# One Trainium2 core, recurrent attention and FFN kernel: a new step plan for units 2 to 5

## The chip, the cores and the metric

The kernel runs on one core of a Trainium2 chip. The metric is device time of one execution in microseconds (us), the median of several runs. The engines are named as in the profile: PE (TensorE), ACT (ScalarE), DVE (VectorE), POOL (GpSimd) and SP (the engine that issues the DMAs). PEld is PE's weight load. Each engine works through its own list of instructions in order and waits on semaphores.

## The reference

The input x is 4 x 1024 x 128 in fp32. H is 16 heads of 8 channels.

```python
xn = _layernorm(x)
qkv = xn @ Wqkv.T + bqkv                       # q, k, v; 16 heads of 8
q, k = rms_norm(q, qn_w), rms_norm(k, kn_w)
attn = softmax(q @ k.T / sqrt(8))              # over 1024 keys, per head
s = (attn @ v) @ Wproj.T + bproj
h = silu(xn @ wg.T) * (xn @ wu.T)              # hidden 384, integer weights / 127
g = silu(h @ wd.T)
out = x + s * g
```

## The kernel before

The 4 x 1024 rows are cut into 8 units of 512 queries; two units share a batch and so its keys. A unit's attention runs in 32 steps: 4 quads of 4 heads, and in each quad 8 tiles of 128 keys. One step of the loop on PE (lines 845 to 856) issues, in this order:

- `weigh_v(n - 1)`: the 4 products of the step before with v (8 matmul records of line 840, into the bank `heads_o`). It waits until both exponentials of step n - 1 are done. At the first tile of a quad it also waits for `o_free`, that is until DVE has copied the last quad's `heads_o` out (`take_heads`, line 1223).
- `score_step(n + 1)`: the 4 score matmuls of the next step (line 823), into two of the three score bank pairs. It waits until the first exponential of step n is done.
- the pieces that the plan puts into step n (`piece_of`, line 655).

ACT computes two exponentials a step ("groups" 2n and 2n + 1, line 967, 128 x 1024 each), 64 in a unit. Between them stand three tanh of the gate (line 898) and one tanh of y (line 902) in each unit, at the groups that the plan names.

The pieces are everything else that PE has to do, 40 a unit, all through one PSUM bank, `misc`:

- `qkv`: q, k and v of the unit two further on, 4 tiles of 3 pieces (line 652, two matmul records each)
- `gate` and `up`: 3 columns each of 2 pieces (line 694, one record each)
- `proj`: the output product of the unit before, 4 pieces (line 700)
- `down`: 12 pieces (line 685, two records each)

A job is such a tile, column, proj or down. Since all share `misc`, the first piece of each job waits (semaphore `free`) until DVE has emptied the bank of the job before: `take_qkv` (lines 1138 and 1139), `ffn_job` (lines 1191 to 1201) or `join` (lines 1238 to 1249). DVE does this at the step in which the job's last piece stands, ahead of its other work of that step, but behind `take_heads`.

The rest of DVE's list is placed step by step by the plan's other arguments: `sums` (sums of squares), `rms` (the reciprocal root by Newton steps, in four parts), `q_turn` and `k_turn` (transposes of q and k in quarters, line 1088), `q_split` and `k_split` (high and low parts, lines 1118 and 1122), `x_stats`, `x_rsqrt`, `x_norm`, `x_turn` (layernorm of the unit three further on), and `x_parts` (high and low part of x for the next unit's gate and up). POOL squares each tile of qkv behind its copy (line 562), multiplies by the root when `rms` is through (line 572), and copies v (line 578). SP stores the split q and k in DRAM and loads them back as rows (lines 421 to 441): the keys of an odd-numbered unit go into the second half of `k_ring`, needed from step 4 of the even unit ahead of it.

Unit 0 has `FIRST_PLAN`, unit 1 `SECOND_PLAN`, units 2 to 5 `PREP_PLAN`, unit 6 `LAST_PLAN`, unit 7 `FINAL_PLAN`. `gate_tanhs` and `y_tanh` count groups: group 15 is the second exponential of step 7.

Of the kernel before, what the change touches and what calls it, by code (L numbers as in the profile page):

```python
# [67 lines left out]
PIECES = {"gate": 2, "up": 2, "kD": 1, "kT": 1, "qT": 1, "proj": T, "qkv": 3, "down": HC * T, "check": 1}  # L68


def spread(name, arg, counts, step):

    out, piece = [], 0
    for n, count in enumerate(counts):
        out += [(step + n, name, arg, piece + k) for k in range(count)]
        piece += count
    assert piece == PIECES[name]
    return out


def halves(name, step):

    return [(step + 2 * c + k, name, c, k) for c in range(HC) for k in range(2)]
# [4 lines left out]
    return [(step + c, name, c, k) for c in range(HC) for k in range(2)]  # L88


class Plan:

    def __init__(self, pieces, y_tanh, gate_tanhs, rms=(), sums=(), k_turn=(), k_split=None, q_turn=(), q_split=None,
# [16 lines left out]
QKV = [(0, "qkv", 0, 0), (1, "qkv", 0, 1), (1, "qkv", 0, 2)] + [  # L110
    (2 + 3 * (t - 1) + k, "qkv", t, k) for t in range(1, T) for k in range(3)]


def ffn_from(step):

    return (halves("gate", step)[:4] + [(step + 4, "gate", 2, 0), (step + 4, "gate", 2, 1)]
            + spread("proj", 0, (2, 2), step + 5) + halves("up", step + 7))
# [6 lines left out]
                  x_turn=(22, 23, 25, 26), x_parts=29)  # L124
SECOND_PLAN = Plan(QKV + [(11, "kT", 2, 0)] + ffn_from(12) + spread("down", 0, (2, 2, 1, 2, 2, 1, 2), 25),
                   3, (32, 35, 37), sums=((4, 0), (8, 1), (10, 2), (11, 3)), rms=(12, 14, 16, 18),
                   k_turn=(21, 22, 24, 25), k_split=26, q_turn=(9, 10, 12, 13), q_split=17,
                   x_stats=5, x_rsqrt=(6, 6, 6, 6), x_norm=27, x_turn=(28, 29, 30, 31), x_parts=30)
PREP_PLAN = Plan(QKV + ffn_from(11) + spread("down", 0, (2, 1, 2, 1, 2, 1, 2, 1), 24),
                 3, (30, 33, 35), sums=((4, 0), (8, 1), (10, 2), (11, 3)), rms=(12, 13, 14, 16),  # L130
                 k_turn=(18, 20, 21, 24), k_split=25, q_turn=(2, 3, 3, 5), q_split=6,
                 x_stats=9, x_rsqrt=(11, 11, 13, 13), x_norm=25, x_turn=(26, 27, 28, 29), x_parts=30)
LAST_PLAN = Plan(halves("gate", 0) + spread("proj", 0, (1, 1, 1, 1), 6) + halves("up", 10)
                 + spread("down", 0, (1,) * 12, 16), 3, (8, 12, 16), q_turn=(2, 3, 4, 5), q_split=7, x_parts=29)
FINAL_PLAN = Plan(halves("gate", 0) + spread("proj", 0, (1, 1, 1, 1), 6) + halves("up", 10)
# [21 lines left out]
def plan_of(i):  # L157

    if i >= UNITS - 2:
        return LAST_PLAN if i == UNITS - 2 else FINAL_PLAN  # L160
    return FIRST_PLAN if i == 0 else SECOND_PLAN if i == 1 else PREP_PLAN

# [1345 lines left out]
```

## Time and profile before

| | |
|---|---|
| median of 3 runs | 545.87 us (545.56 to 545.89) |
| the profiled execution | 544.42 us, of it the span 542.6 us |
| PE busy | 513.1 us, 95% |
| ACT busy | 505.4 us, 93% |
| DVE busy | 331.4 us, 61% |
| POOL busy | 61.0 us, 11% |
| costliest group | ACT probs L967, 512 exponentials, 481.5 us |
| next | PE heads_o L840, 273.6 us; PE scores L823, 130.1 us |
| chain that ended last | PE 39%, ACT 30%, issue 21%, DVE 7% |
| granted TensorE clock | 0.989 mean |

The page gives the shares, the chain names PE and ACT by turns. What a step costs is read best from the timeline of PE: `scores` L823 stands there once a step, so the distance between two of its starts is the length of a step, and what lies between them is what PE did in it.

### The profile page before, as it was taken

How to read it: one execution, taken by the hardware profiler on the slowest of the kernel's cores; microseconds unless marked ns; L12 is line 12 of the kernel's file. 1: busy time of each engine (PE TensorE's matmuls, PEld its weight loads, DVE VectorE, ACT ScalarE, POOL GpSimd, SP SyncE). 2: the span in 40 equal slices, each digit the busy share in tenths (PEclk: the TensorE clock that was granted, in tenths of full speed). 3: DMA queues.
4: the chain of work that ended last, by engine and by line, in shares of the span. 5: the costliest groups of instructions: out<-in, count | busy, mean ns of one | idle time of the engine just before them, and what ended most of it. 6: DMA issues, size and time to landing. Idle time of an engine off the chain costs nothing.

```text
span 542.6 us, 10244 instructions
## 1 busy us (share of the span) xinstructions
PE 513.1 (95%) x3658; PEld 179.8 (33%) x3658; DVE 331.4 (61%) x921; ACT 505.4 (93%) x573; POOL 61.0 (11%) x181
## 2 busy tenths in 40 slices
PE   8888999999999999999999999999999999899993
PEld 5422333333333333333233333333232233222321
DVE  5786864777767688667877688655736520315022
ACT  1789999999999999999999999999999999999991
POOL 4300001200401010011301010000400000000000
PEclk9989999999999999999999999999999999999996
DMA  8065300012452012030342212020241300000000
GB/s 232 7 218 192 116 21 2 21 70 87 137 194 78 21 40 98 21 118 1 92 143 72 85 40 98 22 108 10 59 176 60 116 21 21 21 0 21 1 2 22
DMA packets 27577, 38.78 MB, mean 71 GB/s; under 512 B 2434, under 2 KB 11523, under 8 KB 27523
## 3 DMA queue, kind: packets, MB, share of 16 engines
q1 hardware_dynamic: 25936, 36.97, 20.6%
q10 hardware_dynamic: 1586, 1.13, 0.7%
q8 instruction: 30, 0.49, 0.4%
q14 instruction: 25, 0.20, 0.1%
HBM read 19.21 MB, written 18.87 MB: 70 GB/s over the span
## 4 chain that ended last, share of the span: by engine, by line
PE 39%; ACT 30%; issue 21%; DVE 7%; DVEq 1%; ACTq 0%; DMA 0%
ACT probs L967 28%; PE heads_o L840 18%; PE scores L823 8%; PE misc L685 4%; PE misc L694 3%; PE misc L652 1%; PE scores L767 1%; PE misc L700 1%; DVE post_room L1244 1%; DVE full L1088 1%; ACT tanh_y L902 1%; DVE tanh_gate L1191 1%; DVE gate L1198 1%; DVE joined_x L1249 1%; DVE post_room L1238 1%
## 5 line engine op out<-in xcount | busy, mean ns | idle before, releaser
L967 ACT ACTIVATE probs<-scores 128x1024 f32<-128x1024 f32 x512 | 481.5, 1043 | 10.1 <-PE scores L823 5.9
L840 PE MATMUL heads_o<-probs,v_ring 128*32 128x512 f32 x2048 | 273.6, 606 | 8.3 <-ACT probs L967 5.6
L823 PE MATMUL scores<-q_ring,k_ring 32*128 32x512 f32 x1024 | 130.1, 497 | 5.8 <-ACT probs L967 4.8
L823 PEld LDWEIGHTS scores<-q_ring,k_ring 32*128 32x128 f32 x1024 | 49.2, 181 | 221.0 <-ACT probs L967 179.1
L840 PEld LDWEIGHTS heads_o<-probs,v_ring 128*32 128x32 f32 x2048 | 41.1, 108 | 56.8 <-ACT probs L967 29.3
L1223 DVE STREAM_TRANSPOSE heads_t<-heads_o 128x512 f32<-128x512 f32 x32 | 23.0, 717 | 55.1 <-PE heads_o L840 54.9
L685 PE MATMUL misc<-w_ffn,gate 128*128 128x128 f32 x192 | 40.0, 312 | 0.7 <-DVE gate L1198 0.7
L652 PE MATMUL misc<-wqkv,xT_ring 128*128 128x128 f32 (+1 forms) x146 | 33.9, 323 | 0.8 <-DVEq L1094 0.8
L578 POOL COPY v_ring<-v_all 128x32 f32<-128x32 f32 x128 | 24.9, 248 | 70.0 <-PE heads_o L840 60.8
L685 PEld LDWEIGHTS misc<-w_ffn,gate 128*128 128x128 f32 x192 | 26.6, 189 | 18.0 <-issue 16.9
L1088 DVE STREAM_TRANSPOSE full<-b_sq 32x128 f32<-32x128 f32 x96 | 29.0, 303 | 1.9 <-POOL b_sq L572 0.2
L1088 DVE STREAM_TRANSPOSE xT_ring<-g_all 32x128 f32<-32x128 f32 x96 | 29.0, 302 | 1.6
L1196 DVE TENSOR_SCALAR gate<-misc 128x512 f32<-128x512 f32 x24 | 16.6, 692 | 19.0 <-PE misc L694 18.6
L1198 DVE SCALAR_TENSOR_TENSOR gate<-tanh_gate,misc 128x512 f32<-128x512 f32 x24 | 16.5, 688 | 17.5 <-PE misc L694 16.8
L652 PEld LDWEIGHTS misc<-wqkv,xT_ring 128*128 128x128 f32 x146 | 21.1, 188 | 17.0 <-issue 17.0
L694 PE MATMUL misc<-x_lo,w_ffn 128*128 128x512 f32 x48 | 24.0, 500 | 1.8 <-DVE gate L1198 1.3
L1201 DVE TENSOR_SCALAR y<-misc 128x512 f32<-128x512 f32 x8 | 5.5, 692 | 32.4 <-PE misc L685 32.4
L1088 DVE STREAM_TRANSPOSE full<-a_sq 32x128 f32<-32x128 f32 x80 | 24.2, 302 | 1.4
L694 PE MATMUL misc<-x_hi,w_ffn 128*128 128x512 f32 x48 | 22.8, 475 | 0.0
L562 POOL TENSOR_TENSOR b_sq<-b_qk 128x256 f32<-128x256 f32 x12 | 8.5, 708 | 103.6 <-DVE v_all L1139 103.6
L562 POOL TENSOR_TENSOR a_sq<-a_qk 128x256 f32<-128x256 f32 x12 | 8.1, 676 | 97.6 <-DVE v_all L1139 97.6
L1191 DVE SCALAR_TENSOR_TENSOR tanh_gate<-tanh_gate,gate 128x512 f32<-128x512 f32 x24 | 16.7, 696 | 0.6
(141 smaller groups left out, 315.2 us busy)
## 6 DMA issues: line engine op xcount, KB each, us to landing
q_ring<-q_rows SPq DMA_DIRECT2D x31, 256.0 KB, 3.0
k_ring<-k_rows SPq DMA_DIRECT2D x30, 256.0 KB, 3.4
k_rows<-a_parts SPq DMA_DIRECT2D x8, 512.0 KB, 3.9
q_rows<-a_parts SPq DMA_DIRECT2D x8, 512.0 KB, 3.9
k_rows<-b_parts SPq DMA_DIRECT2D x8, 512.0 KB, 3.4
q_rows<-b_parts SPq DMA_DIRECT2D x8, 512.0 KB, 3.8
x_all<-in_x SPq DMA_DIRECT2D x8, 256.0 KB, 6.5
out<-joined_x SPq DMA_DIRECT2D x8, 256.0 KB, 2.3
```

Of the source, the lines that this page charges most:

```text
L562: nc.gpsimd.tensor_tensor(ws.sq[:, t, :], ws.qk[:, t, :], ws.qk[:, t, :], ALU.mult).then_inc(sq_ready, 1)
L578: return nc.gpsimd.tensor_copy(v_ring[:, q, t, :, 0:HD], src.rearrange("p (h d) -> p h d", d=HD))
L652: return nc.tensor.matmul(bank[:, some], xT_ring[:, u % XT_SLOTS, t * P:(t + 1) * P], wqkv[:, some], start=start, stop=True)
L685: last = nc.tensor.matmul(misc[:, t * D:(t + 1) * D], gate[:, c, t * P:(t + 1) * P], w_ffn[:, 2, c * D:(c + 1) * D], start=c == 0, stop=c ...
L694: last = nc.tensor.matmul(misc_ap, w.bitcast(F32R), part.bitcast(F32R), start=piece == 0, stop=piece == 1)
L823: last = nc.tensor.matmul(scores[:, (g + j // 2) % SRING, j % 2, :], k_ring[rows, q, t * P:(t + 1) * P].bitcast(F32R), q_ring[rows, q, :]. ...
L840: last = nc.tensor.matmul(heads_o[j * VW:(j + 1) * VW, :], v_ring[:, q, t, j, :], probs[:, (2 * n + j // 2) % PRING, j % 2, :], start=t == ...
L967: nc.scalar.activation(probs[:, g % PRING, :, :], scores[:, (i * GROUPS + g) % SRING, :, :], ACT.Exp, scale=SCORE_SCALE).then_inc(probs_re ...
L1088: nc.vector.transpose(out.rearrange("p (t s) -> p t s", t=T)[b:b + VW, :, a:a + VW], tiles[a:a + VW, :, b:b + VW])
L1191: nc.vector.scalar_tensor_tensor(tanh_gate[:, arg, :], tanh_gate[:, arg, :], 1.0, gate[:, arg, :], ALU.add, ALU.mult)
L1198: nc.vector.scalar_tensor_tensor(gate[:, arg, :], tanh_gate[:, arg, :], 0.5 * W_SCALE, misc_ap, ALU.mult, ALU.mult).then_inc(free, 1)
L1223: return nc.vector.transpose(heads_t[:].rearrange("p b m -> p (b m)"), heads_o[:])
```

## The change

Only `PREP_PLAN` changes (and with it two helpers that write its list). The work and its amount stay the same; what moves is the step in which each part stands.

- Gate goes to steps 0, 1, 3, 4, 5, 6 (before 11 to 15).
- qkv: tile 0 with all three pieces in step 2, tiles 1, 2 and 3 in steps 7, 8 and 9 (before one piece a step from 0 to 10, two in step 1).
- proj: one piece a step, 10 to 13 (before two each in 16 and 17). up: 14 to 19 (before 18 to 23). down: one a step, 20 to 31 (before two and one by turns, 24 to 31).
- The tanh of y goes from group 3 to group 5, which is step 2; those of the gate from groups 30, 33, 35 to 15, 17, 19, which are steps 7, 8 and 9. The copy that uses the tanh of y (`gate_of_y`) stays in DVE's step 1.
- DVE's `sums`, `rms`, turns, splits and the layernorm of x are put to other steps.

```diff
+def singles(name, step, arg=0):
+    return [(step + piece, name, arg, piece) for piece in range(PIECES[name])]
+
+def whole_tile(t, step):
+    return [(step, "qkv", t, piece) for piece in range(PIECES["qkv"])]
...
-PREP_PLAN = Plan(QKV + ffn_from(11) + spread("down", 0, (2, 1, 2, 1, 2, 1, 2, 1), 24),
-                 3, (30, 33, 35), sums=((4, 0), (8, 1), (10, 2), (11, 3)), rms=(12, 13, 14, 16),
-                 k_turn=(18, 20, 21, 24), k_split=25, q_turn=(2, 3, 3, 5), q_split=6,
-                 x_stats=9, x_rsqrt=(11, 11, 13, 13), x_norm=25, x_turn=(26, 27, 28, 29), x_parts=30)
+PREP_PLAN = Plan(singles("gate", 0, 0) + whole_tile(0, 2) + singles("gate", 3, 1) + singles("gate", 5, 2)
+                 + whole_tile(1, 7) + whole_tile(2, 8) + whole_tile(3, 9) + singles("proj", 10)
+                 + halves("up", 14) + singles("down", 20),
+                 5, (15, 17, 19), sums=((9, 0), (9, 1), (12, 2), (12, 3)), rms=(12, 17, 19, 21),
+                 k_turn=(23, 24, 25, 26), k_split=26, q_turn=(2, 3, 5, 6), q_split=8,
+                 x_stats=5, x_rsqrt=(10, 10, 12, 12), x_norm=19, x_turn=(21, 23, 25, 26), x_parts=24)
```

## Rows read from the trace of the kernel before

**Rows 1.** The page: the span, and each engine's busy time, share and instructions.

```profile
span 542.6 us, 10244 instructions
PE 513.1 (95%) x3658; PEld 179.8 (33%) x3658; DVE 331.4 (61%) x921; ACT 505.4 (93%) x573; POOL 61.0 (11%) x181
```

**Rows 2.** Windows, units 2 and 3: us, each engine's busy us (instructions), clock, DMA.

```profile
157.08:220.71 63.63, 61.79 (x455) 21.46 (x456) 46.65 (x133) 61.98 (x69) 6.22 (x14) 1.00 0.19 63
220.71:283.14 62.43, 61.62 (x453) 21.25 (x454) 45.49 (x129) 61.57 (x68) 10.11 (x30) 1.00 0.25 81
```

**Rows 3.** Timeline of PE, unit 3, steps 0 to 3: start us, us, instruction.

```profile
222.00 0.51 PE L823 MATMUL scores<-q_ring,k_ring 32*128 32x512 f32 x4
...
223.96 0.50 PE L823 MATMUL scores<-q_ring,k_ring 32*128 32x512 f32 x4
...
226.07 0.51 PE L823 MATMUL scores<-q_ring,k_ring 32*128 32x512 f32 x4
...
227.92 0.51 PE L823 MATMUL scores<-q_ring,k_ring 32*128 32x512 f32 x4
```

**Rows 4.** Timeline of PE, unit 3, steps 23 to 25.

```profile
266.87 0.51 PE L823 MATMUL scores<-q_ring,k_ring 32*128 32x512 f32 x4
...
268.73 0.51 PE L823 MATMUL scores<-q_ring,k_ring 32*128 32x512 f32 x4
...
270.80 0.51 PE L823 MATMUL scores<-q_ring,k_ring 32*128 32x512 f32 x4
```

**Rows 5.** Timeline of ACT, unit 3, step 17: a gate tanh and what follows it.

```profile
254.50 0.68 ACT L898 ACTIVATE tanh_gate<-gate 128x512 f32<-128x512 f32 x1
255.02 8.39 ACT L967 ACTIVATE probs<-scores 128x1024 f32<-128x1024 f32 x9
```

**Rows 6.** Timeline of PE, unit 3, steps 14 to 18, the three gate tanhs.

```profile
248.42 0.51 PE L823 MATMUL scores<-q_ring,k_ring 32*128 32x512 f32 x4
...
250.63 0.50 PE L823 MATMUL scores<-q_ring,k_ring 32*128 32x512 f32 x4 [0.28 <-ACT probs L967]
...
257.14 0.51 PE L823 MATMUL scores<-q_ring,k_ring 32*128 32x512 f32 x4
```

**Rows 7.** Timeline of PE, unit 3, steps 20 and 21.

```profile
260.87 0.51 PE L823 MATMUL scores<-q_ring,k_ring 32*128 32x512 f32 x4
261.71 0.50 PE L694 MATMUL misc<-x_lo,w_ffn 128*128 128x512 f32 x1 [0.34 <-DVE gate L1198]
...
263.14 0.51 PE L823 MATMUL scores<-q_ring,k_ring 32*128 32x512 f32 x4
```

**Rows 8.** Timeline of DVE and POOL, unit 3, steps 18 and 19.

```profile
255.56 2.12 POOL L572 TENSOR_TENSOR b_sq<-b_qk,rs_y 128x512 f32<-128x512 f32 x2 [12.30 <-DVEq L1063]
...
256.85 1.37 DVE L1244 SCALAR_TENSOR_TENSOR post_room<-post_room,g_all 128x512 f32<-128x512 f32 x1
258.30 0.69 DVE L1249 TENSOR_TENSOR joined_x<-post_room,x_all 128x512 f32<-128x512 f32 x1
```

**Rows 9.** Timeline of PE, unit 2, steps 0 and 1.

```profile
158.59 0.51 PE L823 MATMUL scores<-q_ring,k_ring 32*128 32x512 f32 x4
...
161.62 0.51 PE L823 MATMUL scores<-q_ring,k_ring 32*128 32x512 f32 x4
```

**Rows 10.** Timeline of DVE, end of unit 1 and start of unit 2.

```profile
158.43 1.26 DVE L1088 STREAM_TRANSPOSE xT_ring<-g_all 32x128 f32<-32x128 f32 x4
159.81 0.72 DVE L1223 STREAM_TRANSPOSE heads_t<-heads_o 128x512 f32<-128x512 f32 x1
```

**Rows 11.** Timeline of DVE, unit 3, steps 8 and 9.

```profile
236.29 0.42 DVE L1138 TENSOR_TENSOR b_qk<-misc,bqkv_b 128x256 f32<-128x256 f32 x1 [1.92 <-PE misc L652]
236.63 0.28 DVE L1139 TENSOR_TENSOR v_all<-misc,bqkv_b 128x128 f32<-128x128 f32 x1
237.31 0.72 DVE L1223 STREAM_TRANSPOSE heads_t<-heads_o 128x512 f32<-128x512 f32 x1 [0.40 <-PE heads_o L840]
...
238.82 0.42 DVE L1028 TENSOR_REDUCE rs_t<-b_sq 128x32 f32<-128x256 f32 x1
```

**Rows 12.** Timeline of SP's queue, unit 3: loads of the second half of the keys.

```profile
277.26 7.63 SPq L441 DMA_DIRECT2D k_ring<-k_rows  x4
```

**Rows 13.** The page, DMA issues: KB each, median us to landing.

```profile
k_ring<-k_rows SPq DMA_DIRECT2D x30, 256.0 KB, 3.4
```

## The prediction

> **What bounds the kernel now.** I read the page first: PE is busy 95% of the span and ACT 93% [rows 1]. With two engines that close to full, the shares don't say which one ends a step, so I cut the span into units by windows [rows 2]. The changed plan is used by units 2 to 5. Unit 3 takes 62.43 us, units 4 and 5 take the same within 0.1; unit 2 takes 63.63. Then the timeline of PE, where `scores` L823 starts once a step.
>
> A step with one piece takes 227.92 - 226.07 = 1.85 us [rows 3], although a tanh had just put ACT behind, so it is PE's own work that fills it. For a piece of gate or up it is 268.73 - 266.87 = 1.86. A step with two pieces takes 270.80 - 268.73 = 2.07 [rows 4]. So each piece beyond the first costs 0.22 where ACT has nothing more to do than its two exponentials. ACT's own time for a step is a little under 1.85, and a tanh adds 255.02 - 254.50 = 0.52 to it [rows 5]. In a step with a tanh PE therefore has about half a microsecond to spare, which is room for two more pieces (0.44).
>
> PE's pure work in a unit: 32 x 1.85, plus 12 x 0.01 for gate and up, plus 0.22 for each of the 8 pieces beyond one a step (40 - 32): 59.20 + 0.12 + 1.76 = 61.1. Unit 3 takes 62.43, so 1.3 us are waits of PE. I can name them all:
>
> - 0.11 in step 1: 223.96 - 222.00 = 1.96 instead of 1.85 [rows 3]. `weigh_v` waits there for DVE's copy of the last quad. The same wait of about 0.1 stands at step 9; in step 17 it lies under a tanh and in step 25 under a second piece.
> - 0.04 in the step with the tanh of y, two pieces: 226.07 - 223.96 = 2.11 against 2.07 [rows 3].
> - 0.63 around the gate's tanhs: from 248.42 to 257.14 is 8.72 for four steps with 1, 2, 2 and 2 pieces [rows 6], which by work are 1.86 + 2.09 + 2.07 + 2.07 = 8.09. The first of these tanhs stands ahead of a step's first exponential, and PE waits for it with only one piece in hand (0.28 in the row).
> - 0.41 in step 20: 263.14 - 260.87 = 2.27 against 1.86. The first piece of up's second column waits 0.34 for DVE to empty the bank [rows 7], because DVE comes late out of `join`, where one operation took 1.37 [rows 8].
>
> Together 0.11 + 0.10 + 0.04 + 0.63 + 0.41 = 1.29, and 61.1 + 1.3 = 62.4. The sum closes, so I count from here.
>
> **The change part by part.** *Pieces.* Their number stays, so the 61.1 stays. The two-piece steps of down don't vanish as a gain by themselves: the same 8 extra pieces now stand in steps 2, 7, 8 and 9, two in each. What changes is whether PE waits beside them.
>
> *The tanh steps.* With three pieces PE's work of the step is 1.85 + 0.44 = 2.29. ACT's is about 1.83 + 0.52 = 2.35. Following one step through: `weigh_v` needs the second exponential, which starts 0.92 + 0.52 after the first, and is over about 2.5 after it; by its own work PE comes to it about 2.6 after it with three pieces, 2.4 with two, 2.15 with one (an estimate from the distances in rows 3 and 4). So a single tanh with three pieces costs no wait. For three such steps in a row ACT needs 3 x 2.33 to 2.35 = 7.0 and PE 3 x 2.29 = 6.9: nearly a tie. I take 0.05 of waiting for all four together, with bounds of 0 and 0.6 (what the same three tanhs cost now, nearest row: the 0.63 above). The 0.67 of tanh waits thus falls to 0.05.
>
> *The bank.* The wait of 0.41 goes if DVE is never late. Each job is now followed by the next one in the very next step. From one job's last piece to the next one's first PE has one step, 1.85; DVE needs the piece's 0.5, a wait of about 0.15, and 0.62 to 0.69 for the copy (236.29 to 236.91 for a tile [rows 11]), about 1.4 in all. So 0.4 are spare at each of the twelve handovers. I went through DVE's list with the durations of this unit. The tight ones are these. Step 8: `take_heads` runs from 237.31 to 238.82 = 1.51 [rows 11] and starts with the scores of its step, so tile 2 is copied some 0.2 late, of 0.4 plus the 0.44 by which the next step's pieces are later too. Step 9: `q_split` (about 1.4) stands ahead of tile 3's copy and ends just as the tile is full. Step 13: `join` gives the bank back with its first operation, and its later two are over before up's first column is full. In step 12 three microseconds of sums and roots run while no job is ending until step 13. I find no stall, and take 0; bounds 0 and 0.4 a unit (the row of step 20).
>
> What a POOL operation does to DVE is seen in rows 8: L1244 takes 1.37 while POOL's L572 runs, and a like operation, L1249, 0.69. In the new plan `join` no longer meets L572, but `q_split` in step 8 meets POOL's square of tile 2. The page SBUF — State Buffer of the Trainium skill (section "Who interferes with whom") says that VectorE and GpSimd share a port pair that is locked for a whole instruction when VectorE has two inputs in SBUF and GpSimd reads there; the trace agrees with its 1.37. By this rule `q_split` ends some 0.6 later than counted and tile 3's copy 0.3 late, inside the room that step 9's extra pieces leave. It speaks against the change at this one place and raises the first rival's chance, not the sum.
>
> *DVE's copy of the heads.* Steps 9 and 1 were the exposed ones. Step 9 now has three pieces in the step before and a tanh, so its 0.1 is covered. Steps 17 and 25 lose their cover. So three exposed waits (1, 17, 25) of 0.1 for two: 0.3.
>
> *Units 3 to 5:* 61.14 + 0.3 + 0.05 = 61.5, from 62.43: 0.9 each, 2.7 in all.
>
> *Unit 2* has a stall of its own: from 158.59 to 161.62 is 3.03 for a step [rows 9], 1.18 too long. The old plan asks there for qkv's first tile, whose x is turned last. The new one asks for the gate, whose x is ready earlier. But the stall stays: DVE turns that x (158.43) before it copies the heads, at 159.81 to 160.53 [rows 10], and `weigh_v` needs this copy whatever piece stands before it. I count 61.14 + 1.18 + 0.22 (a second piece of unit 1's last step) + 0.2 + 0.05 = 62.8, from 63.63: 0.8.
>
> *The queues.* The split of the keys ends, by the list, some 57 us into the unit, 5 later than now. SP's loads of the keys' second half start now at 277.26, 56.6 into the unit [rows 12], so they will start at about 61.5; they land 3.4 later [rows 13], and are needed at step 3 of the next unit, about 69. Some 3 to 4 us are left. q is split 7 later, but its loads are needed a unit's end later. Nothing.
>
> **Sum.** 2.7 + 0.8 = 3.5 us. The profiled span goes from 542.6 to 539.1. The profiled execution (544.42) lies 1.45 below the median of the runs, so I take the difference, not the level: 545.87 - 3.5 = 542.4.
>
> **Rivals.** *A, a late bank.* One handover a unit is missed by DVE, at step 8 or 9 (`take_heads`, `q_split` and POOL's square meet there) or behind the x work. For: only 0.2 to 0.4 of room, and DVE can't turn its order round. Against: the room is there by the rows. Price up to 0.4 x 4 = 1.6: 544.0.
>
> *B, the three tanhs in a row are ACT's.* ACT falls behind by more than PE's extra pieces fill, as it did in the old plan, where 0.63 was lost. Then the gain is 0.9 - 0.55 a unit, 4 x 0.35 = 1.4: 544.4. For: ACT at 93%, and the two sums are within 0.1. Against: then PE had one piece less a step.
>
> *C, slower: the keys come late.* The second half of the keys for units 4 and 6 is 5 us later in SP's queue. If the loads take x longer than the 3 to 4 us of room, PE stops for x at step 3, twice. It decides from landings of about 7 us, and is slower than before only from about 9 (2 x 1.8 lost eats the 3.5). Landings are 3.4: improbable. At 10 us x is 3.1, twice 6.2: 548.6.
>
> *D, next to nothing:* A and B together, 0.2% of the time (about what a measurement of this kernel can tell from no change) or less in gain: 545.2.
>
> **Chances.** Forecast 0.62, A 0.13, B 0.13, D 0.07, C 0.05. Faster by over 0.2% (below 544.8): forecast, A and B, 0.88. Same 0.07. Slower 0.05. The range goes down to 541.2, for a unit at 61.2 with no waits left at all (4 x 0.3), and up to 544.8, which takes in A and B.
>
> **What would show it.** In the changed trace: units 3 to 5 of 61.5; steps of one piece at 1.85 between two starts of L823 everywhere but in steps 1, 17, 25 (1.95); steps 2, 7, 8, 9 at 2.3 to 2.35, and no wait on ACT beside them; no PE wait on a DVE copy; unit 2 of 62.8 with its 3.03 step still there; PE busy nearly all of a unit. Wrong it would be if steps 10 to 31 showed 1.85 broken by waits for L1139, L1196 or L1198 (A), if starts of L823 in steps 7 to 10 lay 2.4 or more apart (B), or if step 3 of units 4 and 6 stood still (C).

## The result and the profile after

The changed kernel takes 541.84 us (median of 4 runs, 540.52 to 542.04), the kernel before, run beside it, 545.71 us. The ratio is 0.9926, with a 95% interval of 0.9911 to 0.9941: 3.9 us faster, where 3.5 were forecast.

The page of the changed kernel. The helpers moved the lines: L835 is the scores line (L823 before), L852 the products with v (L840), L664 the pieces of qkv (L652), L706 gate and up (L694), L697 down (L685), L712 proj (L700).

```profile
span 540.0 us, 10244 instructions
PE 513.8 (95%) x3658; PEld 180.7 (33%) x3658; DVE 328.6 (61%) x921; ACT 504.8 (93%) x573; POOL 57.1 (11%) x181
```

Set against [rows 1] these shares tell nothing: PE and ACT are as busy as before. The windows do. Each starts where PE issues the scores line in the unit's step 0; columns as in [rows 2]. First the changed kernel's units 2, 3, 4 and 5, then the four of them together, after and before.

```profile
159.72:222.26 62.54, 61.39 (x457) 21.24 (x453) 45.92 (x133) 61.28 (x69) 5.99 (x14) 1.00 0.19 64
222.26:283.71 61.45, 61.37 (x456) 21.23 (x453) 44.75 (x129) 61.42 (x69) 8.46 (x30) 1.00 0.21 70
283.71:345.16 61.45, 61.38 (x456) 21.23 (x452) 44.76 (x129) 61.41 (x69) 5.99 (x14) 1.00 0.23 78
345.16:406.63 61.47, 61.41 (x456) 21.24 (x453) 35.55 (x89) 61.45 (x69) 8.40 (x30) 1.00 0.23 76
```

```profile
159.72:406.63 246.91, 245.56 (x1812) 84.95 (x1809) 170.99 (x480) 245.56 (x273) 28.84 (x88) 1.00 0.22 72
```

```profile
158.59:409.19 250.60, 246.38 (x1813) 84.96 (x1809) 173.80 (x480) 246.49 (x273) 32.66 (x88) 1.00 0.22 72
```

Units 3 to 5 take 61.45 each, against 62.43 of unit 3 in [rows 2]; the four units together 246.91 against 250.60, so 3.69 us less. PE's record of busy time is 245.56 of 246.91, and 1.1 of the 1.35 between them is one step of unit 2 (see its experiment below). The record hides short waits: by the sum of the steps below, about 0.35 of the 61.45 of units 3 to 5 are still waits of PE.

The span fell by less, 2.6 us (542.6 to 540.0). The difference lies ahead of unit 2, in code that both kernels share, and comes and goes between executions (last section). Below I therefore measure each kernel by this stretch of units 2 to 5, in its profiled execution, as well as by its median. Ratios are always against the kernel before, run beside the kernel in question.

The timeline of PE in the changed kernel, unit 3, steps 6 to 10: start us, us, instruction.

```profile
233.93 0.51 PE L835 MATMUL scores<-q_ring,k_ring 32*128 32x512 f32 x4
...
235.80 0.50 PE L835 MATMUL scores<-q_ring,k_ring 32*128 32x512 f32 x4
236.23 0.94 PE L664 MATMUL misc<-wqkv,xT_ring 128*128 128x128 f32 x6
...
238.09 0.51 PE L835 MATMUL scores<-q_ring,k_ring 32*128 32x512 f32 x4
238.53 0.94 PE L664 MATMUL misc<-wqkv,xT_ring 128*128 128x128 f32 x6
...
240.43 0.51 PE L835 MATMUL scores<-q_ring,k_ring 32*128 32x512 f32 x4
...
242.73 0.51 PE L835 MATMUL scores<-q_ring,k_ring 32*128 32x512 f32 x4
...
244.58 0.51 PE L835 MATMUL scores<-q_ring,k_ring 32*128 32x512 f32 x4
```

This answers to [rows 6]. Between two starts of L835 lie 1.87, 2.29, 2.34, 2.30 and 1.85. The six records of L664 are a whole tile, three pieces. No row of the stretch shows PE idle on ACT. Only the middle one of the three exceeds PE's own 2.29, by 0.05: that is all the waiting beside the three tanhs, where it was 0.63. No row names what this 0.05 waits for. The copy of the heads is over at 238.95, 0.49 before the `weigh_v` that needs it (239.44), so ACT is the likelier, but that is argued and not shown.

The timeline of DVE over the same steps (L1150 and L1151 copy a tile, L1235 the heads, L1130 and L1134 split q), and POOL's square of tile 2:

```profile
237.21 0.42 DVE L1150 TENSOR_TENSOR b_qk<-misc,bqkv_b 128x256 f32<-128x256 f32 x1 [0.31 <-PE misc L664]
...
238.23 0.72 DVE L1235 STREAM_TRANSPOSE heads_t<-heads_o 128x512 f32<-128x512 f32 x1 [0.40 <-PE heads_o L852]
...
239.74 0.42 DVE L1150 TENSOR_TENSOR b_qk<-misc,bqkv_b 128x256 f32<-128x256 f32 x1
240.08 0.28 DVE L1151 TENSOR_TENSOR v_all<-misc,bqkv_b 128x128 f32<-128x128 f32 x1
240.28 0.48 DVE L1130 TENSOR_SCALAR a_parts<-full,norm_w 128x512 fp32r<-128x512 f32 x1
240.84 0.93 DVE L1134 SCALAR_TENSOR_TENSOR a_parts<-full,norm_w,a_parts 128x512 f32<-128x512 f32 x1
241.86 0.42 DVE L1150 TENSOR_TENSOR b_qk<-misc,bqkv_b 128x256 f32<-128x256 f32 x1
```

```profile
240.44 0.79 POOL L574 TENSOR_TENSOR b_sq<-b_qk 128x256 f32<-128x256 f32 x1 [1.92 <-DVE v_all L1151]
```

The first tile is copied as soon as it is full. The second waits for the heads (no idle time stands before 239.74) and is through at 240.36, half a microsecond before PE's next piece (0.44 after 240.43). The third starts right behind the split, at 241.86, and is through at 242.49; PE's next piece starts at 243.16. So the tight place is where it was sought, and it holds. L1134 takes 0.93 beside POOL's square and 0.75 elsewhere in this trace: the split lost 0.18, not the 0.6 that I allowed for. POOL's square was under way when L1134 started at 240.84 and ended at 241.23, so only 0.39 of it was left.

### The profile page after: what moved, and what is told of

The parts are those of the page before. It is cut to its first block, busy times and chain, and to the rows that moved or that the text cites. A ratio compares the mean times of both kernels' runs of the same rounds, so it can differ in the third digit from the quotient of the medians.

```text
span 540.0 us, 10244 instructions
## 1 busy us (share of the span) xinstructions
PE 513.8 (95%) x3658; PEld 180.7 (33%) x3658; DVE 328.6 (61%) x921; ACT 504.8 (93%) x573; POOL 57.1 (11%) x181
## 4 chain that ended last, share of the span: by engine, by line
ACT 43%; issue 31%; PE 20%; DVE 4%; ACTq 1%; DVEq 0%; DMA 0%
ACT probs L979 41%; PE heads_o L852 8%; PE scores L835 4%; ACT tanh_gate L910 2%; PE misc L697 2%; PE scores L779 1%; PE misc L664 1%; PE misc L706 1%; ACT tanh_y L914 1%; PE scores L664 1%; ACTq L978 1%; DVE heads_t L1235 0%; PE misc L712 0%; PE misc L651 0%; PE misc L789 0%
## 5 line engine op out<-in xcount | busy, mean ns | idle before, releaser
L852 PE MATMUL heads_o<-probs,v_ring 128*32 128x512 f32 x2048 | 273.6, 606 | 8.5 <-ACT probs L979 5.4
L835 PE MATMUL scores<-q_ring,k_ring 32*128 32x512 f32 x1024 | 130.5, 499 | 4.5 <-ACT probs L979 3.6
L835 PEld LDWEIGHTS scores<-q_ring,k_ring 32*128 32x128 f32 x1024 | 49.3, 182 | 219.8 <-ACT probs L979 179.3
L852 PEld LDWEIGHTS heads_o<-probs,v_ring 128*32 128x32 f32 x2048 | 41.2, 108 | 56.6 <-ACT probs L979 26.4
L1235 DVE STREAM_TRANSPOSE heads_t<-heads_o 128x512 f32<-128x512 f32 x32 | 22.9, 717 | 58.8 <-PE heads_o L852 58.7
L697 PE MATMUL misc<-w_ffn,gate 128*128 128x128 f32 x192 | 44.2, 321 | 0.7 <-DVE gate L1210 0.7
L697 PEld LDWEIGHTS misc<-w_ffn,gate 128*128 128x128 f32 x192 | 27.8, 188 | 21.9 <-issue 20.8
L590 POOL COPY v_ring<-v_all 128x32 f32<-128x32 f32 x128 | 21.9, 225 | 55.3 <-PE heads_o L852 45.5
L664 PE MATMUL misc<-wqkv,xT_ring 128*128 128x128 f32 (+1 forms) x146 | 26.5, 304 | 0.0
L706 PE MATMUL misc<-x_lo,w_ffn 128*128 128x512 f32 x48 | 24.0, 500 | 0.5 <-DVE a_parts L1134 0.5
L706 PE MATMUL misc<-x_hi,w_ffn 128*128 128x512 f32 x48 | 23.2, 484 | 0.0
L664 PEld LDWEIGHTS misc<-wqkv,xT_ring 128*128 128x128 f32 x146 | 19.0, 190 | 9.3 <-issue 9.1
L712 PE MATMUL misc<-wproj,post_room 128*128 128x128 f32 x64 | 15.2, 337 | 2.4 <-DVE post_room L1231 2.4
```

Source lines behind the costliest of these rows:

```text
L590: return nc.gpsimd.tensor_copy(v_ring[:, q, t, :, 0:HD], src.rearrange("p (h d) -> p h d", d=HD))
L664: return nc.tensor.matmul(bank[:, some], xT_ring[:, u % XT_SLOTS, t * P:(t + 1) * P], wqkv[:, some], start=start, stop=True)
L697: last = nc.tensor.matmul(misc[:, t * D:(t + 1) * D], gate[:, c, t * P:(t + 1) * P], w_ffn[:, 2, c * D:(c + 1) * D], start=c == 0, stop=c ...
L706: last = nc.tensor.matmul(misc_ap, w.bitcast(F32R), part.bitcast(F32R), start=piece == 0, stop=piece == 1)
L835: last = nc.tensor.matmul(scores[:, (g + j // 2) % SRING, j % 2, :], k_ring[rows, q, t * P:(t + 1) * P].bitcast(F32R), q_ring[rows, q, :]. ...
L852: last = nc.tensor.matmul(heads_o[j * VW:(j + 1) * VW, :], v_ring[:, q, t, j, :], probs[:, (2 * n + j // 2) % PRING, j % 2, :], start=t == ...
```

## The experiments

All edits are to the plans alone; each kernel does the whole computation. The profiled stretches of units 2 to 5 are from one execution each. Step n is the distance from the scores that PE issues in its step n to the next ones. It holds step n's pieces and the `weigh_v` behind them; the wait for the heads, which the prediction names by the loop step of that `weigh_v` (1, 9, 17, 25), therefore stands in the distances 0, 8, 16 and 24.

### The late bank alone

```diff
 PREP_PLAN (of the kernel before)
-                 k_turn=(18, 20, 21, 24), k_split=25,
+                 k_turn=(20, 21, 22, 24), k_split=25,
```

> The old plan with one edit in units 2 to 5: the first quarter of k's turn goes from step 18 to 20 (k_turn 20, 21, 22, 24). My theory: the 0.41 us in step 20 of each unit was the bank handed over late behind this turn and the slow join; the step falls from 2.27 to 1.86 and nothing else moves, so 4 x 0.4 = 1.6 us faster. Rival (DVE is simply too full there, and the lateness moves on to the next handover): within 0.5 us of before, with a longer step 22 or 24.

Measured: 543.41 us against 545.65, ratio 0.9967 (0.9956 to 0.9978), 2.2 us faster; units 2 to 5 together 249.02, 1.58 less than before. PE's timeline, unit 3, steps 20 and 21:

```profile
261.58 0.50 PE L823 MATMUL scores<-q_ring,k_ring 32*128 32x512 f32 x4
262.02 0.50 PE L694 MATMUL misc<-x_lo,w_ffn 128*128 128x512 f32 x1
...
263.44 0.51 PE L823 MATMUL scores<-q_ring,k_ring 32*128 32x512 f32 x4
```

Against [rows 7]: the piece now follows 0.44 after the scores, with no wait, and the step takes 1.86 instead of 2.27. No later step grew. The edit moves three quarters of the turn (18, 20, 21 to 20, 21, 22), not one as the expectation says. L1244 still takes 1.37 beside POOL here, so the place of the turn alone was enough to lose the wait. DVE was not too full; the turn stood in the wrong place. By this the bank is worth 1.6 of the change's 3.7.

### The half of the step alone

```diff
 PREP_PLAN (of the kernel before)
-                 3, (30, 33, 35), ...
+                 3, (31, 33, 35), ...
```

> The old plan with the first gate tanh one group later (groups 31, 33, 35: each ahead of a step's second exponential, as in the new plan), pieces where they were. My theory: what counts is how many pieces stand beside the tanhs, not the half of the step. Three tanhs in a row with two pieces each: 0.15 on entry and 0.25 twice = 0.65 of waiting against 0.63, so within 0.5 us of before. Rival (the even group was what cost): the 0.35 of step 14 goes, 4 x 0.35 = 1.4 us faster.

Measured: 543.76 us, ratio 0.9983 (0.9967 to 0.9999); units 2 to 5 249.58, 1.02 less than before. My 0.5 was missed. PE's timeline, unit 3, steps 14 to 18:

```profile
249.30 0.51 PE L823 MATMUL scores<-q_ring,k_ring 32*128 32x512 f32 x4
...
253.37 0.50 PE L823 MATMUL scores<-q_ring,k_ring 32*128 32x512 f32 x4
...
254.81 1.06 PE L840 MATMUL heads_o<-probs,v_ring 128*32 128x512 f32 x8 [0.30 <-ACT probs L967]
...
258.06 0.51 PE L823 MATMUL scores<-q_ring,k_ring 32*128 32x512 f32 x4
```

The four steps that I reasoned about came as forecast: 258.06 - 249.30 = 8.76, against 8.72 in [rows 6]. The 0.35 of step 14 is gone, and in its place PE waits more in the steps behind it (0.30 on ACT in the row). So the same three tanhs cost the same whether the first stands at group 30 or 31. The gain came from step 20, the bank's: it fell from 2.27 to 1.99. DVE and POOL in unit 3 show why:

```profile
257.77 1.09 DVE L1244 SCALAR_TENSOR_TENSOR post_room<-post_room,g_all 128x512 f32<-128x512 f32 x1
```

```profile
256.20 2.11 POOL L572 TENSOR_TENSOR b_sq<-b_qk,rs_y 128x512 f32<-128x512 f32 x2 [12.06 <-DVEq L1063]
```

PE gives `join` its input later against POOL's L572, so L1244 starts 1.57 behind it and not 1.29 as in [rows 8], and takes 1.09, not 1.37. In both it ends 0.54 or 0.55 after POOL is through, and without POOL it takes 0.69: it waits for POOL's end. That 0.28 is what step 20 lost. The page SBUF — State Buffer of the Trainium skill ("Who interferes with whom") describes this as a lock on a shared port pair; the two traces agree. The rival's 1.4 was nearer to the total. The 0.35 of step 14 did go, as it said, but the next steps took it back, and the gain came from elsewhere.

### The new plan with the old layout of down

```diff
 PREP_PLAN (of the new kernel)
-                 + halves("up", 14) + singles("down", 20),
+                 + halves("up", 14) + spread("down", 0, (2, 1, 2, 1, 2, 1, 2, 1), 24),
```

> The new plan with down laid as in the old one (two and one piece by turns in steps 24 to 31, none in 20 to 23). My theory: a step without a piece still takes 1.85, because ACT's two exponentials fill it, and a second piece costs 0.22; four of them are 0.88 a unit, less 0.1 at step 25 where the second piece hides the wait for the heads: 4 x 0.78 = 3.1 us slower than the new kernel, about 545.0. Rival (PE catches up in the empty steps and pays the pieces back): no slower than the new kernel, 541.8.

Measured: 543.99 us, ratio 0.9976 (0.9964 to 0.9989); units 2 to 5 249.39, 2.48 more than the new kernel. PE's timeline, unit 3, from step 20, the first without a piece, to step 24 with two:

```profile
263.40 0.51 PE L835 MATMUL scores<-q_ring,k_ring 32*128 32x512 f32 x4
264.09 1.06 PE L852 MATMUL heads_o<-probs,v_ring 128*32 128x512 f32 x8 [0.18 <-ACT probs L979]
265.08 0.50 PE L835 MATMUL scores<-q_ring,k_ring 32*128 32x512 f32 x4
265.95 1.06 PE L852 MATMUL heads_o<-probs,v_ring 128*32 128x512 f32 x8 [0.37 <-ACT probs L979]
...
270.62 0.51 PE L835 MATMUL scores<-q_ring,k_ring 32*128 32x512 f32 x4
271.05 0.71 PE L697 MATMUL misc<-w_ffn,gate 128*128 128x128 f32 x4
```

The steps with two pieces cost what was forecast, 2.07. The four empty ones took 1.68 and then about 1.85 each, 270.62 - 263.40 = 7.22 instead of 7.40: the first one lets PE run up to ACT by 0.17, and from then on PE stands idle for 0.3 to 0.4 in each. So 0.62 a unit, not 0.78. PE can work ahead of ACT by a tenth or two, not by a piece a step.

### The tanh of y beside one piece

```diff
 PREP_PLAN (of the new kernel)
-                 5, (15, 17, 19), ...
+                 3, (15, 17, 19), ...
```

> The new plan with the tanh of y back at group 3, that is in step 1 with its one piece; qkv's first tile stays whole in step 2. My theory: PE waits in step 1 for what the pieces don't fill, 0.38 less the 0.1 that the wait for the heads there takes anyway, and step 2 keeps its 2.29: 0.27 in each of units 3 to 5, nothing in unit 2 whose first steps stand still anyway: 0.8 us slower than the new kernel, 542.6. Rival (ACT's queue of ready exponentials evens out one step): the same as the new kernel, step 2 then 2.0 instead of 2.29.

Measured: 542.96 us, ratio 0.9952 (0.9932 to 0.9971); units 2 to 5 247.72, 0.81 more than the new kernel. PE's timeline, unit 3, steps 1 and 2:

```profile
225.31 0.50 PE L835 MATMUL scores<-q_ring,k_ring 32*128 32x512 f32 x4
225.74 0.50 PE L706 MATMUL misc<-x_hi,w_ffn 128*128 128x512 f32 x1
226.42 1.06 PE L852 MATMUL heads_o<-probs,v_ring 128*32 128x512 f32 x8 [0.18 <-ACT probs L979]
227.42 0.51 PE L835 MATMUL scores<-q_ring,k_ring 32*128 32x512 f32 x4
```

Step 1 takes 2.11 instead of 1.86, step 2 still 2.30. As forecast the loss falls on units 3 to 5 alone, 0.27 each; unit 2 did not change. The room beside a tanh is lost if the pieces come one step later.

### The gate's tanhs one group earlier

```diff
 PREP_PLAN (of the new kernel)
-                 5, (15, 17, 19), ...
+                 5, (14, 16, 18), ...
```

> The new plan with the gate's tanhs one group earlier (14, 16, 18: each ahead of a step's first exponential), pieces where they are. My theory: the first tanh then meets PE before it has reached the three pieces of step 7 (the scores wait for the first exponential with one piece in hand): a wait of 0.35 appears ahead of step 7's pieces, and the third tanh's room is used up before the pieces of step 9: 0.3 to 0.35 a unit, 1.2 to 1.4 us slower than the new kernel, 543.1. Rival (only the count of tanhs and pieces in the stretch matters): the same as the new kernel.

Measured: 543.61 us, ratio 0.9971 (0.9960 to 0.9982); units 2 to 5 248.17, 1.26 more than the new kernel. PE's timeline, unit 3, steps 6 and 7:

```profile
233.02 0.51 PE L835 MATMUL scores<-q_ring,k_ring 32*128 32x512 f32 x4
...
235.25 0.50 PE L835 MATMUL scores<-q_ring,k_ring 32*128 32x512 f32 x4 [0.28 <-ACT probs L979]
235.68 0.94 PE L664 MATMUL misc<-wqkv,xT_ring 128*128 128x128 f32 x6
...
237.54 0.51 PE L835 MATMUL scores<-q_ring,k_ring 32*128 32x512 f32 x4
```

The wait stands ahead of step 7's pieces: step 6 takes 2.23 with its one piece, and 0.03 comes back in step 8 (2.31 for 2.34). Units 3 to 5 take 0.31 more each; the loss that I expected ahead of step 9's pieces did not come. The half of the step matters once the pieces fill the room: here the tanh comes before PE has the pieces that should fill it.

### Unit 2's first step

```diff
 SECOND_PLAN (of the new kernel)
-                   ..., x_norm=27, x_turn=(28, 29, 30, 31), x_parts=30)
+                   ..., x_norm=27, x_turn=(28, 29, 30, 30), x_parts=30)
```

> The new kernel with one edit in unit 1's plan: the last quarter of x's turn goes from step 31 to 30, so that DVE does it before it waits for down's last piece and not after. My theory of unit 2's first step (3.03 instead of 1.85): weigh_v waits for DVE's copy of the heads, which stands behind y's copy and this turn (1.26 and a drain). With the turn gone from there the step falls to about 1.95: 1.1 us faster than the new kernel, 540.7. Rival (the step is long for the loads of q and k or for x itself): no change, 541.8.

Measured: 540.40 us, ratio 0.9917 (0.9888 to 0.9946); units 2 to 5 245.83, 1.08 less than the new kernel. In the new kernel the wait stood as forecast, in unit 2's step 0:

```profile
161.75 1.06 PE L852 MATMUL heads_o<-probs,v_ring 128*32 128x512 f32 x8 [1.10 <-DVE heads_t L1235]
```

and in this one DVE copies the heads (L1235) right behind y, and the step takes 162.17 - 160.21 = 1.96:

```profile
160.21 0.51 PE L835 MATMUL scores<-q_ring,k_ring 32*128 32x512 f32 x4
...
161.17 1.06 PE L852 MATMUL heads_o<-probs,v_ring 128*32 128x512 f32 x8
162.17 0.51 PE L835 MATMUL scores<-q_ring,k_ring 32*128 32x512 f32 x4
```

```profile
159.33 0.69 DVE L1213 TENSOR_SCALAR y<-misc 128x512 f32<-128x512 f32 x1 [1.19 <-PE misc L697]
160.35 0.72 DVE L1235 STREAM_TRANSPOSE heads_t<-heads_o 128x512 f32<-128x512 f32 x1 [0.33 <-PE heads_o L852]
```

The quarter that was moved fitted into time in which DVE had nothing to do before y.

### And unit 1's down

On top of the last edit:

```diff
-SECOND_PLAN = Plan(... + ffn_from(12) + spread("down", 0, (2, 2, 1, 2, 2, 1, 2), 25),
+SECOND_PLAN = Plan(... + ffn_from(12) + spread("down", 0, (2, 2, 2, 2, 2, 2), 26),
```

> As the kernel before this one, and in unit 1 down goes as two pieces a step from step 26 to 31, with none in step 25. Step 25 of unit 1 takes 2.85 because down's first piece waits for the copy of up's last column, which stands behind the heads of step 24. My theory: step 25 falls to 1.85 to 1.95, six steps of 2.07 follow where there were four of 2.07 and two of 1.85: 0.9 less 0.44, so another 0.5 us, 540.2. Rival (the wait moves to step 26): no gain over f.

Measured: 540.23 us, ratio 0.9899 (0.9875 to 0.9924). The two medians (540.40 and 540.23) are too near to tell the kernels apart; unit 1 does, by windows of the kernel before this edit and of this one:

```profile
96.33:160.21 63.88, 62.14 (x460) 21.59 (x456) 50.39 (x144) 62.02 (x69) 11.64 (x32) 1.00 0.28 96
```

```profile
95.95:159.10 63.15, 62.01 (x460) 21.48 (x456) 50.39 (x144) 62.07 (x69) 11.65 (x32) 1.00 0.28 97
```

0.73 less, where I had said 0.5: the empty step 25 took 1.64, not 1.85, much as the first empty step of the run with down's old layout did (1.68). This kernel beats both of the case: 5.35 us under the kernel before.

## Why the prediction was right

- *The work of PE sets the step.* Held. Its sum, 61.1 a unit, is what is left when the waits are taken off the new units: 61.45 less three distances of 1.95 (0.3) and the 0.05 of step 8.
- *A piece beyond the first costs PE 0.22; beside a tanh it fills time in which PE would otherwise wait.* Held both ways: three pieces beside a tanh take 2.29 to 2.34, next to no more than PE's own 2.29, and the steps with two pieces where no tanh stands take 2.07 (the run with down's old layout).
- *The tanh waits fall from 0.67 to 0.05.* Held: 0.05 in step 8, none in 2, 7 and 9. The run with the tanh of y at group 3 and the one with the even groups each bring part of them back, by 0.27 and 0.31 a unit, at the steps forecast. Rival B is out.
- *The bank's 0.41 goes and no handover takes its place.* Held, and shown alone (1.58 for the four units). Rival A is out: of DVE's tight copies that of step 8 starts at 239.74, about 0.2 late as forecast and still in time, and that of step 9 is not late at all, where I had 0.3 by the port rule. The mis-sized term is the split's loss beside POOL, 0.6 in the prediction and 0.18 here.
- *The heads' 0.1 stands at steps 1, 17 and 25.* Held: the distances 0, 16 and 24 are 1.95 in units 3 to 5, and 16 and 24 in unit 2, where the first is the stall of 3.03.
- *Unit 2 keeps its stall.* Held: 3.03 in the new trace too, DVE's copy of the heads is its cause, and it went with one turn.
- *The keys.* Later by 5 as worked out, and harmless: SP's loads of the second half now start at 282.90, 60.6 into the unit, where by the same cut they started 55.3 into it (277.26 - 222.00). The scores that need the first of them start at 289.82, 6.9 later. The loads issued here landed in 2.8 to 5.8, so 3.0 were left by the median of 3.9 and 1.1 by the slowest, where I had counted 3 to 4. No step 3 is longer. Rival C is out.

```profile
282.90 1.77 SPq L453 DMA_DIRECT2D k_ring<-k_rows  x4
```

The sum: bank 1.6, tanhs 4 x 0.62 = 2.5, one more exposed wait for the heads in each unit -0.4: 3.7, as measured. Forecast were 2.7 for units 3 to 5 (2.82 measured: before 409.19 - 222.00 = 187.19, after 406.63 - 222.26 = 184.37) and 0.8 for unit 2 (0.87). The 62.8 forecast for unit 2 counts from the scores one step earlier, by which cut it takes 62.75. The profiled span was forecast at 539.1 and came to 540.0, because of the start of the kernel and not of these units. What I had not seen is smaller: that an empty step gives 0.17 back, and that part of the bank's wait in the old plan was POOL's, through L1244, so that a change of `join`'s time against POOL moves it too.

## What to carry to other kernels

Where two engines are both near full, find the length of a step from the starts of one instruction, price one piece of side work by a step with one more of it, and list the waits until the sum closes; the change is then worth the waits that it removes, not the work that it moves. Side work belongs beside the other engine's longer steps, in the same step and in hand before that engine begins its extra operation. An engine in program order should do what others wait for first: one turn of 1.3 us in front of a copy cost 1.1 us of the whole.

## What the runs showed of the hardware

The start of the kernel, the same instructions in all of these kernels, varied more than most of the effects above. Unit 1's first scores start at 94.68 us in the profiled execution of before, at 95.84 in that of after, and at 96.89 in that of the run with the tanh of y at group 3. Windows to unit 0's first scores, and over unit 0, of before and then of this last one (the clock is the last column but two):

```profile
0.00:28.31 28.31, 23.24 (x76) 13.99 (x76) 19.31 (x78) 12.98 (x31) 12.88 (x49) 1.00 0.40 114
28.31:94.68 66.37, 62.17 (x456) 21.02 (x456) 45.23 (x138) 62.12 (x68) 2.50 (x5) 0.97 0.33 112
```

```profile
0.00:29.49 29.49, 24.64 (x76) 14.91 (x76) 19.65 (x78) 13.20 (x31) 12.90 (x49) 0.94 0.39 113
29.49:96.89 67.40, 63.49 (x456) 21.36 (x456) 44.99 (x138) 62.31 (x68) 2.46 (x4) 0.95 0.33 109
```

The granted clock of TensorE is 1.00 and 0.97 in the one, 0.94 and 0.95 in the other: it stands longer at the lower of its two levels (1.2 instead of 2.4 GHz). In before it is down for 3.4 us, from 28.5 to 32, in unit 0's first steps; in the run with the tanh of y at group 3 for 10.2 us, from just before 26 to 36. In before PE was busy for 3.44 of the 6 us ahead of 28, in the other for 1.62 of the 3 us from 23 to 26. The longer stretch goes with the 1.0 us in unit 0 and with part of the 1.2 before it.

Not all of the spread is the granted clock. In the run of unit 2's first step, unit 0's first scores start at 29.79, 1.5 later than in before, with a clock of 1.00 up to there. The twelve products with wqkv in its set-up take 6.13 where they take 4.76 in before (the median record is 696 ns instead of 486, single ones take about 980 in both), and what follows them starts at 19.64 instead of 18.23. Of what slows them, and of what makes the clock stay down longer in one execution than in another, these runs show nothing. From unit 2 on the clock is 1.00 in all windows, and the length of a unit repeats to a few hundredths between kernels that share its plan, which is why windows over the changed units tell apart what medians of a few runs can't.
